# Feed-forward products by one level of Strassen's scheme, weights cast by the loading DMA

### Which function is being tuned?

```python
def _L0_ffn_ref(x, proj1, proj1_bias, proj2, proj2_bias, gate_w):
    # per batch row: x (2048, 2048), proj1 (8192, 2048), proj2 (2048, 8192)
    h = jax.nn.gelu(jnp.einsum('lne,he->lnh', x, proj1) + proj1_bias, approximate=False)
    out = jnp.einsum('lnh,eh->lne', h, proj2) + proj2_bias
    return out

x = x + _L0_attn_ref(_layernorm(x, axis=-1), ...)
x = x + _L0_ffn_ref(_layernorm(x, axis=-1), ...)
```

### What was edited?

Both feed-forward products are computed by one level of Strassen's scheme. A unit is two row tiles of the result (2 x 128) by two halves of 512 tokens; the contraction is cut in two by the parity of its 128-row tiles. Seven products of 8 matmuls (128x128 by 128x512) give what 64 matmuls gave, 56 in all. The operands of the seven products on the token side are made once: X7 in the layer norm, G7 after the gelu, seven slots of 512 columns for each pair of feature tiles (four quarters, of which two are replaced by differences, and three sums). Those on the weight side are made by VectorE for every unit (w_c, w_ab, w_de). Product terms that share a sign are accumulated in PSUM; the part that both diagonal results need goes through ssum, by a ScalarE copy and two VectorE adds. A unit of weights is one 2 MB load of float32, laid out on the host so that a partition reads 16 KB in one piece; GpSimd issues it, and the DMA writes bf16. The stores of the result are issued by SyncE straight from r1acc.

```diff
-    nc = bass.Bass("TRN2", target_bir_lowering=False)
+    nc = bass.Bass("TRN2", target_bir_lowering=False,
+                   dynamic_dma_scratch_size=4096)
...
-    p1T = dram("p1T", [C, HF])
-    p2T = dram("p2T", [HF, C])
+    p1q = dram("p1q", [HF // 256, 128, 4096])
+    p2q = dram("p2q", [NHB * (NC_ // 2), 128, 4096])
...
-    xn2 = at("xn2", 128, NC_ * TH, BF16, QB)
-    hblk = at("hblk", 128, HB * TH, BF16, QB + 32 * KB)
...
-    p1stg = [at(f"p1stg{i}", 128, C, F32, LO + 8 * KB * i) for i in range(2)]
-    p2stg = [at(f"p2stg{i}", 128, C, F32, LO + 16 * KB + 8 * KB * i)
-             for i in range(2)]
-    p1bf = [at(f"p1bf{i}", 128, C, BF16, LO + 32 * KB + 4 * KB * i)
-            for i in range(2)]
-    p2bf = [at(f"p2bf{i}", 128, C, BF16, LO + 40 * KB + 4 * KB * i)
-            for i in range(2)]
...
+    X7 = at("X7", 128, NPR * 7 * NW, BF16, QB)
+    quad = [at("quad0", 128, 4096, BF16, QB + 56 * KB),
+            at("quad1", 128, 4096, BF16, LO + 56 * KB)]
+    G7 = at("G7", 128, NPR * 7 * NW, BF16, LO)
+    w_ab = at("w_ab", 128, 2048, BF16, LO + 64 * KB)
+    w_c = at("w_c", 128, 1024, BF16, LO + 68 * KB)
+    w_de = at("w_de", 128, 2048, BF16, LO + 70 * KB)
+    ssum = [at(f"ssum{i}", 128, NW, F32, LO + 74 * KB + 2 * KB * i)
+            for i in range(3)]
...
+    def slots(buf, k):
+
+        return buf[:, k * 7 * NW:(k + 1) * 7 * NW].rearrange(
+            "p (s n) -> p s n", n=NW)
+
+    def slot(buf, k, i):
+        return buf[:, (k * 7 + i) * NW:(k * 7 + i + 1) * NW]
...
+        NPU = 2 * NHB * NPR
+
+        def h_unit(q):
+            return (q // NPR) * 2 * NPR + q % NPR
+
+        def o_unit(q):
+            return (q // NPR) * 2 * NPR + NPR + q % NPR
+
+        @block.gpsimd
+        def _(g):
+            g.wait_ge(wo_mm, NC_)
+            g.wait_ge(r1_sum, NC_)
+            for n in range(2 * NPU):
+                b, r = divmod(n, 2 * NPR)
+                src = (p1q[(b % NHB) * NPR + r] if r < NPR else
+                       p2q[(b % NHB) * NPR + r - NPR])
+                if n >= 2:
+                    g.wait_ge(de_done, n - 1)
+                    g.wait_ge(prod, 7 * (n - 2) + 2)
+                g.dma_start(out=quad[n % 2][:], in_=src
+                            ).then_inc(w_in[n % 2], 16)
...
+                        sync.wait_ge(o_st, 16 * NC_)
+                        sync.wait_ge(r1_st[0], 16 * (NC_ // 2))
+                        sync.wait_ge(r1_st[1], 16 * (NC_ // 2))
+                        sync.dma_start(
+                            out=r1acc[:].rearrange("p (c t) -> p c t", t=TH),
+                            in_=r1T.rearrange("(c p) t -> p c t", p=128)
+                        ).then_inc(r1_in, 16)
...
+                        if c % 2 == 1:
+                            x = slots(X7, c // 2)
+                            v.wait_ge(xn2_done, hf * NC_ + c + 1)
+                            v.tensor_add(x[:, 5:7, :], x[:, 0:2, :],
+                                         x[:, 2:4, :])
+                            v.tensor_add(x[:, 4, :], x[:, 0, :], x[:, 3, :]
+                                         ).then_inc(x7_sum)
+                            v.wait_ge(x7_sum, hf * NPR + c // 2 + 1)
+                            v.tensor_sub(x[:, 1:3, :], x[:, 1:3, :],
+                                         x[:, 0:4:3, :]).then_inc(x7_done)
...
+        def products(hf, psX, psY, psZ):
+
+            @block.tensor
+            def _(t):
+                def product(bank, w, k0, buf, i, opens, closes, ks):
+                    for k in ks:
+                        last = t.matmul(
+                            bank[:], w[:, k0 + k * 128:k0 + (k + 1) * 128],
+                            slot(buf, k, i), start=(opens and k == 0),
+                            stop=(closes and k == NPR - 1),
+                            skip_group_check=True)
+                    return last
+
+                def unit(n, buf, ready, x_free, y_free, x_seen, y_seen):
+
+                    X, Y, Z = psX[n % 2], psY[n % 2], psZ[n % 2]
+                    q = quad[n % 2]
+                    first, rest = (range(NPR - 1), [NPR - 1]) if ready else (
+                        range(NPR), [])
+                    t.wait_ge(w_in[n % 2], 16 * (n // 2 + 1))
+                    x_free()
+                    last = product(X, q, 0, buf, 2, True, True, first)
+                    if not rest:
+                        last.then_inc(prod)
+                    y_free()
+                    last = product(Y, q, 3072, buf, 1, True, True, first)
+                    if not rest:
+                        last.then_inc(prod)
+                    t.wait_ge(c_done, n + 1)
+                    if n >= 2:
+                        t.wait_ge(s_done, n - 1)
+                    last = product(Z, w_c, 0, buf, 4, True, True, first)
+                    if rest:
+                        ready()
+                        product(X, q, 0, buf, 2, True, True, rest
+                                ).then_inc(prod)
+                        product(Y, q, 3072, buf, 1, True, True, rest
+                                ).then_inc(prod)
+                        last = product(Z, w_c, 0, buf, 4, True, True, rest)
+                    last.then_inc(prod)
+                    t.wait_ge(ab_done, n + 1)
+                    t.wait_ge(snap, n + 1)
+                    product(X, w_ab, 0, buf, 3, False, True, range(NPR)
+                            ).then_inc(prod)
+                    t.wait_ge(s1_done, n + 1)
+                    product(Y, w_ab, 1024, buf, 0, False, True, range(NPR)
+                            ).then_inc(prod)
+                    t.wait_ge(de_done, n + 1)
+                    x_seen()
+                    product(X, w_de, 1024, buf, 6, False, True, range(NPR)
+                            ).then_inc(prod)
+                    y_seen()
+                    product(Y, w_de, 0, buf, 5, False, True, range(NPR)
+                            ).then_inc(prod)
+
...
+                t.wait_ge(x7_done, (hf + 1) * NPR)
+                for hb in range(NHB):
+                    b = hf * NHB + hb
+                    for p in range(NPR):
+                        q = b * NPR + p
+                        n = h_unit(q)
+                        unit(n, X7, None, lambda: h_free(n, 0),
+                             lambda: h_free(n, 1),
+                             lambda: t.wait_ge(gel, 4 * q + 1),
+                             lambda: t.wait_ge(gel, 4 * q + 2))
+                    for i in range(NPR):
+                        q = b * NPR + i
+                        n = o_unit(q)
+                        if i == 0:
+                            t.wait_ge(g_done, (b + 1) * NPR - 1)
+                        unit(n, G7,
+                             (lambda: t.wait_ge(g_done, (b + 1) * NPR))
+                             if i == 0 else None,
+                             lambda: h_free(n, 0), lambda: h_free(n, 1),
+                             lambda: t.wait_ge(accd, 4 * q + 1),
+                             lambda: t.wait_ge(accd, 4 * q + 2))
+
+            @block.scalar
+            def _(a):
+                for hb in range(NHB):
+                    b = hf * NHB + hb
+                    for p in range(NPR):
+                        n = h_unit(b * NPR + p)
+                        g = slots(G7, p)
+                        m = hb * HB + 2 * p
+                        a.wait_ge(prod, 7 * n + 1)
+                        a.activation(ssum[n % 3][:], psX[n % 2][:],
+                                     AF.Identity, bias=f32(0.0)
+                                     ).then_inc(snap)
+                        a.wait_ge(prod, 7 * n + 4)
+                        a.activation(g[:, 2, :], psX[n % 2][:], AF.Gelu,
+                                     bias=b1f[:, m:m + 1]).then_inc(gel)
+                        a.wait_ge(prod, 7 * n + 5)
+                        a.activation(g[:, 1, :], psY[n % 2][:], AF.Gelu,
+                                     bias=b1f[:, m + 1:m + 2]).then_inc(gel)
+                        a.wait_ge(pre, 2 * (b * NPR + p) + 1)
+                        a.activation(g[:, 0, :], psX[n % 2][:], AF.Gelu,
+                                     bias=b1f[:, m:m + 1]).then_inc(gel)
+                        a.wait_ge(pre, 2 * (b * NPR + p) + 2)
+                        a.activation(g[:, 3, :], psY[n % 2][:], AF.Gelu,
+                                     bias=b1f[:, m + 1:m + 2]).then_inc(gel)
+                    for i in range(NPR):
+                        n = o_unit(b * NPR + i)
+                        a.wait_ge(prod, 7 * n + 1)
+                        a.activation(ssum[n % 3][:], psX[n % 2][:],
+                                     AF.Identity, bias=f32(0.0)
+                                     ).then_inc(snap)
+
+            @block.vector
+            def _(v):
+                def weights_c(n):
+                    q = quad[n % 2]
+                    v.wait_ge(w_in[n % 2], 16 * (n // 2 + 1))
+                    if n >= 1:
```

(268 more changed lines are left out.)

113 lines of the change are left out of this document (3 added, 110 removed).

### What did one profiled run look like?

One profiled execution on the slowest core, in us unless ns is written; L12 is line 12 of the kernel. 1 busy time (PEld: TensorE's weight loads), 2 busy tenths in 40 slices (PEclk: granted clock), 3 DMA queues, 4 the chain that ended last, 5 costly groups with the idle time before them and its releaser, 6 DMA issues.

```text
span 3604.6 us, 51396 instructions; the slowest of 8 cores (3590.2 to 3604.6 us)
## 1 busy us (share of the span) xinstructions
PE 3167.2 (88%) x20240; PEld 1619.6 (45%) x20240; DVE 1427.4 (40%) x2429; ACT 991.4 (28%) x1823; POOL 34.0 (1%) x64
## 2 busy tenths in 40 slices
PE   4299988888888888995999999999929999999999
PEld 1144446555565565442444444444404444444444
DVE  2512247777777775224122231222341222312223
ACT  4024456666666664112100101001021001010010
POOL 0000000000000000000000000000000000000000
PEclk8699999999999999997999999999959999999999
DMA  5212210000000001662655565566836556655666
GB/s 190 70 47 81 72 36 2 2 2 2 2 2 2 2 2 48 190 178 62 137 156 149 151 160 143 150 152 161 216 99 154 152 151 151 163 141 153 152 162 188
DMA packets 620061, 381.06 MB, mean 106 GB/s; under 512 B 7089, under 2 KB 605489, under 8 KB 615730
## 3 DMA queue, kind: packets, MB, share of 16 engines
q1 hardware_dynamic: 611762, 344.23, 37.2%
q0 software_dynamic: 8064, 33.56, 2.5%
HBM read 352.60 MB, written 25.17 MB: 105 GB/s over the span
## 4 chain that ended last, share of the span: by engine, by line
PE 72%; ACT 10%; DVE 7%; DMA 6%; issue 4%; ACTq 0%; DVEq 0%; SPq 0%; POOLq 0%
PE pso L898 24%; PE psh L883 22%; PE psqk L380 8%; ACT xn L530 8%; PE pso L627 6%; PE pvps L497 6%; DVE xn L550 3%; DMA p1stg<-p1T 2%; PE ps_t L484 2%; PE psvt L333 2%; DMA xstg<-xT 1%; PE sc L472 1%; DMA r1acc<-r1T 1%; ACT qbuf L509 1%; DMA outT<-t 1%
## 5 line engine op out<-in xcount | busy, mean ns | idle before, releaser
L883 PE MATMUL psh<-xn,p1bf 128*128 128x512 bf16 x4096 | 893.0, 381 | 75.6 <-DVE p1bf L851 75.5
L898 PE MATMUL pso<-hblk,p2bf 128*128 128x512 bf16 x4096 | 885.3, 379 | 12.5 <-ACT hblk L914 12.5
L883 PEld LDWEIGHTS psh<-xn,p1bf 128*128 128x128 bf16 x4096 | 401.9, 98 | 565.8 <-issue 88.2
L530 ACT ACTIVATE xn<-sc 128x896 bf16<-128x896 f32 (+7 forms) x736 | 553.5, 773 | 308.8 <-PE sc L472 254.8
L898 PEld LDWEIGHTS pso<-hblk,p2bf 128*128 128x128 bf16 x4096 | 400.2, 98 | 497.6 <-issue 16.2
L914 ACT ACTIVATE hblk<-psh,b1f 128x1024 bf16<-128x1024 f32 x128 | 142.6, 1114 | 1410.2 <-PE psh L883 1410.2
L851 DVE CAST p1bf<-p1stg 128x2048 bf16<-128x2048 f32 x128 | 156.8, 1226 | 658.5 <-PE psh L883 579.9
L864 DVE CAST p2bf<-p2stg 128x2048 bf16<-128x2048 f32 x128 | 157.1, 1227 | 615.9 <-PE pso L898 585.1
L472 PE MATMUL sc<-kbuf,qbuf 128*128 128x512 bf16 x1024 | 293.5, 380 | 87.6 <-ACT xn L530 75.0
L550 DVE COPY xn<-ps_t 128x2048 bf16<-128x2048 bf16 x256 | 312.2, 1220 | 95.6 <-PE ps_t L484 95.6
L484 PE MATMUL ps_t<-ident_s,xn 128*128 128x128 bf16 x4096 | 270.8, 219 | 82.1 <-DVE xn L550 77.7
(11 more groups left out here) (83 smaller groups left out, 1120.5 us busy)
## 6 DMA issues: line engine op xcount, KB each, us to landing
p1stg<-p1T SPq DMA_DIRECT2D x128, 1024.0 KB, 8.0
p2stg<-p2T SPq DMA_DIRECT2D x128, 1024.0 KB, 6.1
wstg<-wqT SPq DMA_DIRECT2D x16, 1024.0 KB, 5.9
wstg<-woT SPq DMA_DIRECT2D x16, 1024.0 KB, 10.7
xblk<-xT SPq DMA_DIRECT2D x16, 1024.0 KB, 6.1
xstg<-xT SPq DMA_DIRECT2D x8, 1024.0 KB, 5.8
xstg<-xT POOLq DMA_DIRECT2D x8, 1024.0 KB, 5.8
r1T<-r1b POOLq DMA_DIRECT2D x16, 512.0 KB, 7.2
```

What stands on the lines that cost most here:

```text
L530: last = a.activation(p_sb[u % 3][:, lo:hi], sc[sh][:, lo - sh * TH:hi - sh * TH], AF.Exp, bias=f32(bias), scale=f32(SCALE), accum_out=Zp[ ...
L883: last = t.matmul(psh[hc % 2][:, ns * 512:(ns + 1) * 512], p1bf[hc % 2][:, c * 128:(c + 1) * 128], xn2[:, c * TH + ns * 512: c * TH + (ns ...
L898: last = t.matmul(pso2[i % 2][:, ns * 512:(ns + 1) * 512], p2bf[i % 2][:, hc * 128:(hc + 1) * 128], hblk[:, hc * TH + ns * 512: hc * TH + ...
```

### How fast was the old version?

| | |
|---|---|
| time, median of 3 runs | 3658.74 us (3593.24 to 3830.83) |
| span of the profiled execution, slowest core | 3604.6 us |
| spans of the 8 cores in it | 3590.2 to 3604.6 us |
| granted TensorE clock, mean of the two dies | 0.968 and 0.967 |
| busy: TensorE, VectorE, ScalarE | 3167.2, 1427.4, 991.4 us |
| feed-forward stage, from the second layer norm on | 1649 us to the end |
| DMA rate while the feed-forward products run | about 150 GB/s |

### What was predicted before the run?

TensorE was taken to bound the feed-forward products; -222 + 30 - 20 - 10 = -222 us, less perhaps 10 us of new waits, takes 3593 to about 3380 us undisturbed; predicted 3400 us, range 3330 to 3530.

### Did it help?

Faster: a run takes 5.7% less time than it did.

| | before | after |
|---|---|---|
| time, median of 5 runs | 3658.74 us | 3393.34 us |
| fastest and slowest of the runs | 3593.24 to 4078.91 us | 3388.93 to 3744.21 us |
| span of the profiled execution, slowest core | 3604.6 us (core 1) | 3391.7 us (core 7) |
| granted TensorE clock, the two dies | 0.968, 0.967 | 0.964, 0.962 |
| busy: TensorE, VectorE, ScalarE, GpSimd | 3167.2, 1427.4, 991.4, 34.0 us | 2951.1, 1980.8, 1102.5, 87.1 us |

Three of the five executions before and one of the five after took 1.8 to 13.5% longer than the fastest of their kernel (in the one after, one die's granted clock was 0.85 to 0.86); they move the medians and are left out of the ratio. The other, undisturbed runs stand at 0.9431 of those before, 95% interval 0.9412 to 0.945: faster by 5.7%, some 204 us.

What follows compares the result with a forecast made beforehand.

Steps and rivals of the forecast that it cites:

- the matmuls: Feed-forward products on TensorE: 7168 matmuls instead of 8192, at 0.217 us each, 222 us less, all on the path.
- the layer norm's added operands: Layer norm before the products: 1.8 us more for each of 16 pairs, about 30 us, as TensorE waits.
- the turn between the halves: Last matmul to reload of r1acc: 31 us cut to about 12 by stores straight from r1acc, 20 us less.
- waits of the first block: First block, loads coming two per 15.5 us where TensorE needs them in 13.9: may give back 10 us.
- new waits: Products: results wanted at least one product (1.7 us) later, so few waits; perhaps 10 us added to the time.
- VectorE's work fitting beside a unit of products: Added work per unit, 7.7 us hidden and 8.7 us output, fits beside the unit's 12.2 us of TensorE.
- The 20 us added for the median: Whole kernel: about 3380 us undisturbed, some more in the median, so 3400 us predicted.
- The strongest rival: GpSimd's 2 MB cast loads take 15.5 us against 12.2 per unit; kernel ends near 3800 us; slower given 0.14.

### Why was the prediction right?

The main cause: TensorE bounds this stage, and the change takes 1024 of its 8192 matmuls away at 0.216 us each, 221 us, without making it wait for the work that was added. With 1016 matmuls put back as a redundant eighth product, all else kept, the kernel took 3610.3 us, against 3393.3 with seven and 3598.2 for the kernel before: 217 us for 1016 matmuls. The kernel before with the new loads alone, and no Strassen, took 3589.0 us, 9 us less.

The forecast was a sum: -222 us for the matmuls, +30 for the layer norm's added operands, -20 at the turn between the halves, -10 for waits of the first block, +10 for new waits, -212 in all; and it rested on VectorE's work fitting beside a unit of products. Here is each part, with what core 7 shows in the traces before and after (spans 3598.8 and 3391.7 us, -207).

- **The matmuls, -222 us by the mean cost of one.** Right. Measured -229.5 us in the two stretches of products: 221 us by count (each group of 8 takes 1.73 us in the chain), and some 8 us because TensorE used to wait for the gelu at the 8 changes to the output tiles, 12.5 us in all, and now waits 3.3 us in all for a copy there. This second part was not in the forecast.
- **VectorE fits beside a unit, 7.7 and 8.7 us of 12.2.** Right. It is busy 493 us of the 778.5 of a stretch, so 7.7 us a unit on average, and never holds TensorE up apart from the layer norms; of the 10 us allowed for new waits nothing came beyond the 3.3 us for ScalarE's copy. The adds took 0.68 us for 1024 bf16 columns and 1.22 for 2048, and those at PSUM 0.69 for 512 float32 columns, as forecast. The Trainium skill, page "Advanced Engine Details and Errata", section "VectorE Performance Modes", lists for tensor_tensor only the mode of two elements per cycle on one port, the one that doesn't use the port shared with GpSimd; the trace agrees as far as it goes: a further bf16 column costs 0.53 ns (682 ns for 1024, 1221 for 2048) and a further float32 column at PSUM 1.03 ns (691 ns for 512, 1219 for 1024), and GpSimd issued every load in 0.53 to 0.62 us with VectorE busy 63% of the time.
- **The layer norm's added operands, +30 us, on the path.** Right, and 3.6 us too high: 13.4 us in the first half and 13.0 in the second, that is some 14 us of adds (8 pairs at 1.74 us) less 1.2 us for the weight cast that TensorE no longer awaits. With the second half's operands left out the kernel took 3377.8 us, about 15 less.
- **The turn between the halves, -20 us.** This step failed. The forecast said that "31 us pass from the last matmul to the reload of r1acc", and that stores straight from r1acc would cut them to 12. It read the chain of waits as if the last TensorE row in it were TensorE's last work: there the chain leaves TensorE for a sum and the stores that the next sums waited for, while TensorE went on with four more tiles, until 2610.2 us, 4.1 us ahead of the reload (1.6 on core 7). So there was almost nothing to cut. Now 6.0 us pass, as the reload waits for the last store from the very buffer that it fills. So this part costs 4.4 us more on core 7, where 20 less were forecast. The reload itself fell from 32.2 to 26.5 us, which wasn't forecast; why wasn't tested.
- **The first block's waits for loads, -10 us.** They existed on some cores: core 1's first stretch of products took 903 us before and core 7's 893. Core 1 is no longer held up, but core 7 sets the end now and had nothing to gain. Between the slowest cores of the two profiled executions, 3604.6 and 3391.7 us, at most 5.8 us of it are in the result, the lead that core 7 had on core 1 before.

So the sum of -212 us came out as -207 on core 7, and some luck is in that closeness. The turn was taken 24 us too favourably and the first block 10; on the other side stood 7.5 us more at the matmuls, 3.6 less at the layer norm, 5.7 by the shorter reload, 2.3 less behind the last matmul and the 10 us of new waits, whose 3.3 are counted with the matmuls already. The mechanism was right, and the errors of its smaller terms nearly cancelled. The 20 us added for the median, to 3400 us, met nothing: the measured median, 3393, is that of an undisturbed run.

**The strongest rival, that the loads would not keep up, with 3800 us.** It said that GpSimd's loads of 2 MB would take 15.5 us each where a unit leaves 12.2. It did not come true, and the runs show that this hung on the rows, the stretches of memory that a load reads in one piece. A load of 2 MB, laid out as 16 KB in one piece per partition, landed 8.2 us after its issue (7.9 to 13.9), and was issued every 12.1 us. With 512-byte rows instead, each load split into two, the kernel took 3615.5 us, 222 us more; with the same split and rows of 8 KB it took 3391.7. So the rival took its price, 15.5 us per 2 MB, from rows that the change does away with; with 512-byte rows on the new queue 2 MB took 13.2 us. Without the new layout, on this queue and with this change's scratch setting (dynamic_dma_scratch_size, 4096, which no run varied), the change would have gained nothing. The Trainium skill, page "DMA: Bandwidth & Descriptors", section "Anatomy of one DMA — SWDGE (gpsimd) path", gives 2.0 us plus the bytes at 436 GB/s, which as an estimate makes 6.8 us for the 2 MB read; the traces have 8.2 from issue to landing, 1.4 more, and the measured time decides.

### What carries over to other kernels?

Where TensorE is busy without gaps and the other engines have room, a scheme that trades an eighth of the matmuls for elementwise work is worth its count of matmuls, and the part of that work that must be done before the first matmul is paid in full: here 221 us gained against 26 paid. Fewer matmuls raise the rate at which weights are wanted, so look at the row length of their loads before taking the saving for granted: the same change with 512-byte rows was 0.5% slower than the kernel without it. A forecast that comes out right in its sum can still hold a term of the wrong sign, as the turn did here; compare the terms one by one. And read the end of an engine's work from its own timeline, never from where the chain of waits leaves it.

### What did the runs show of the hardware?

- Loads that cast float32 to bf16 on their way, by GpSimd's queue, kept up with 2 MB per 12.1 us on each of the 8 cores (spans 3376.8 to 3391.7 us; TensorE waits for no load on any of them) and took the DMA engines less time than the plain loads of 512-byte rows before: on core 7 a DMA share of 0.49 to 0.51 during the products, against 0.60 to 0.63.
- On that queue 1 MB of 512-byte rows was issued only every 6.6 us, the issue itself taking 1.14 us; two pieces of 1 MB with long rows went out within 1.07 us.
- The granted clock is 0.62 of full speed over the turn, where TensorE has little to do, and 1.00 in the products. The first 8 matmuls after the layer norm take 3.57 us at a granted clock of 0.50 (the level of 1.2 GHz) and the next 8 take 2.5 at 0.71 on average, against 1.73 us for every 8 from then on, so 2.6 us in each half:

```profile
2608.05 3.57 PE psX L836 x8
2611.62 2.50 PE psY L836 x8
2614.13 1.73 PE psZ L836 x8
```
